# A gated residual stack: weight parts, float32 down products and wider gate operands in the second half

## The chip, the cores and the metric

The kernel runs on one core of a Trainium2 chip. The metric is the device time of one execution in microseconds. TensorE multiplies, ScalarE (ACT) evaluates functions and copies, VectorE (DVE) and GpSimd (POOL) do elementwise work, SyncE (SP) issues the loads.

## The reference, cut

Eight blocks act one after another on x, 8 sequences of 128 rows of width 256; each adds a gated branch of the layer norm of x:

```python
x = x + tanh(g_xattn[0]) * L0_xattn(layernorm(x), ctx, ...)   # linear attention, gated
x = x + tanh(g_ffn[0])   * L0_ffn(layernorm(x), ...)          # 8 low-rank experts, top 2
x = x + tanh(g_xattn[1]) * L1_xattn(layernorm(x), ctx, ctx)   # attention over widths, 8 heads
x = x + tanh(g_ffn[1])   * L1_ffn(layernorm(x), ...)          # 2 shared + 16 routed experts, top 4
x = x + tanh(g_xattn[2]) * L2_xattn(layernorm(x), ctx, mask)  # masked attention
x = x + tanh(g_ffn[2])   * L2_ffn(layernorm(x), ...)          # gated feed forward
x = x + tanh(g_xattn[3]) * L3_xattn(..., layernorm(x), ctx)   # exponential-decay scan
x = x + tanh(g_ffn[3])   * L3_ffn(layernorm(x), ...)          # 8 low-rank adapters, top 2
```

The gated feed forward is, with 704 hidden units:

```python
g = einsum('th,ih->ti', xf, gate_w) * gate_s
u = einsum('th,ih->ti', xf, up_w) * up_s
out = einsum('ti,hi->th', silu(g) * u, down_w) * down_s
```

## The kernel before

X stays in SBUF as eight blocks of 128 rows, two groups of four (g = 0, 1). Each engine has its own instruction list, written out by hand in order, and the lists meet in semaphores; `second_half` (L1973) is the list for the last five blocks.

Accurate products are made of fp32r parts: a value is split in a high part (ScalarE copies it to fp32r) and a low part (a subtraction on POOL for weights, on VectorE for activations), and `three_products` (L1042) issues low x high, high x low, high x high.

**Experts** (`Experts`, L1059). 47 loads of a 128x512 chunk: 3 shared ones, then 22 chunks of routed experts for group 0 and the same 22 for group 1. An item i is one chunk for one group, its load is i + 3. For each, ScalarE's `high_part` (L1177) and POOL's `low_part` (L1162) make the parts, in 4 buffers, so that the high part of a load waits for the `second` of the item 4 before. TensorE runs `first(i)` (six products over 512 columns) and then `second(i - 2)` (twelve over 256); `first(i)` waits for the low part of its load. ScalarE's relu, VectorE's multiplication by the gates (L1284), ScalarE's high part (L1231) and VectorE's low part (L1287) lie between them. Ahead of the items, `tensor_head` (L1336) turns the gates to 18 rows (16 routed and 2 shared), spreads them over 128 rows with the selectors `sel` (L1333, `spread_gates`) and adds the biases `b2` (L1378): plain float32 products in which 18 rows of the array are used. In `first_adapters` the eight-row weights and `up_bias` (L700) do the same with 8 rows.

**The interleaved part.** While items 22 to 43 run, the masked attention (`MaskedAttention`) of group 0 and the transposes for the feed forward of group 0 are threaded in, and the parts of its weights are made: `scale_down` (L1568, POOL, multiplies the down columns by `down_s` in place), `high_part` (L1575, ScalarE, waits for `scale_down`), `low_part` (L1579, POOL), all on six 128x768 chunks with three load buffers. On POOL, parts 0, 1 and 2 stand behind the expert low parts of loads 37, 39 and 42 (L2012); on ScalarE they stand behind items 33, 35 and 38 (L2046), so behind the high parts of loads 38, 40 and 43. Chunks 4 and 5 keep their parts where the experts' parts are, and SP issues their loads only behind `load_rows`, which waits for all expert products (L1998).

**Feed forward** (`GatedFeedForward`, L1510). Item k is a chunk of a group, 12 in all. `first(k)`: twelve products over 512 columns (gate half, then up half). `scalar_front` (tanh of the gate half, scaled copy of the up half), `vector_front` (two VectorE operations, giving `gated`), `scalar_back` (ScalarE, high part of `gated`), `vector_back` (VectorE, low part), `second(k)`: twelve products over 256 columns. The attention of group 1 is threaded into items 0 to 5, the scan's exponents (`tensor_exponents`, L1750), scans and fractions (`vector_fraction`, L1791) into items 6 to 11. Every norm is statistics and means on VectorE, then on POOL an addition of epsilon (L205, L1025) and a power (L207, L1027), then the scaling on VectorE.

## Time and profile before

| | us |
|---|---|
| median of 3 runs | 513.38 (511.09 to 516.57) |
| profiled execution, its own time | 509.75 |
| its span | 507.6 |
| TensorE busy | 416.3 (82%) |
| VectorE busy | 341.1 (67%) |
| ScalarE busy | 220.4 (43%) |
| POOL busy | 164.4 (32%) |

The mean granted clock of TensorE over the span was 0.918 of full speed. Full speed is 2.4 GHz, the lower level 1.2 GHz. The page's chain that ended last is 39% TensorE, 29% VectorE, 12% issue, 10% ScalarE, 5% POOL and 4% DMA. Times of instructions overlap a little, since matmuls are pipelined; the starts of neighbours give the rate. By stage: attention and adapters to 86 us, attention over widths to about 190, expert head to 217, expert group 0 to 282, group 1 with the masked attention threaded in to 361, feed forward to 449, the rest of the scan and the adapters to the end.

### The profile page before, as it was taken

The numbers are of one execution on the slowest core, as the hardware profiler recorded it, in microseconds if no ns is written. First come the engines' busy times: TensorE is split into PE (matmuls) and PEld (weight loads), VectorE is DVE, ScalarE is ACT, GpSimd is POOL, SyncE is SP. The second block draws the span as 40 slices with busy tenths as digits, with TensorE's granted clock in tenths as the row PEclk, the third lists the DMA queues.
The fourth block names the chain that finished last, engine by engine and source line by source line (L and its number), as shares of the span: only waits on it lengthen the run. The fifth ranks groups of instructions, "written<-read, shape, count | busy, mean of one in ns | idle before, by whom it ended". The sixth has DMA issues, their size and how long they took to land.

```text
span 507.6 us, 7240 instructions
## 1 busy us (share of the span) xinstructions
PE 416.3 (82%) x2652; PEld 315.8 (62%) x2652; DVE 341.1 (67%) x688; ACT 220.4 (43%) x369; POOL 164.4 (32%) x165
## 2 busy tenths in 40 slices
PE   4999686589998978999999999777969689727365
PEld 1566453355554557689999788667858568615354
DVE  2635886757888935157676876466565855997984
ACT  1542023247765553266666466455344324301112
POOL 1100103967573101244444555557150000215000
PEclk9999999559999989789999999899989889978679
DMA  8700010112120100122325322220010000000002
GB/s 251 228 1 1 18 67 0 43 46 81 45 75 33 65 0 22 43 62 85 102 85 170 103 72 83 74 63 23 12 55 1 2 0 1 0 0 0 1 6 78
DMA packets 15705, 26.59 MB, mean 52 GB/s; under 512 B 2378, under 2 KB 6710, under 8 KB 15670
## 3 DMA queue, kind: packets, MB, share of 16 engines
q1 hardware_dynamic: 15670, 26.13, 16.6%
q8 instruction: 21, 0.34, 0.3%
q14 instruction: 14, 0.11, 0.1%
HBM read 25.01 MB, written 1.05 MB: 51 GB/s over the span
## 4 chain that ended last, share of the span: by engine, by line
PE 39%; DVE 29%; issue 12%; ACT 10%; POOL 5%; DMA 4%; SPq 1%; DVEq 0%; ACTq 0%; POOLq 0%
DVE arena_f L1284 5%; PE banks L1045 4%; ACT arena_r L1231 4%; PE banks L1047 4%; PE banks L1046 4%; PE banks L441 3%; PE banks L980 3%; PE banks L462 3%; DVE arena_f L1802 3%; DVE arena_f L829 2%; DMA arena_r<-arena_r 2%; DVE xn_all L1033 2%; PE banks L939 2%; DVE xn_all L194 2%; PE banks L960 1%
## 5 line engine op out<-in xcount | busy, mean ns | idle before, releaser
L1164 POOL TENSOR_TENSOR arena_r<-arena_f,arena_r 128x512 fp32r<-128x512 f32 x47 | 64.7, 1377 | 88.9 <-ACT arena_r L1180 88.8
L1045 PE MATMUL banks<-arena_r 128*128 128x256 f32 x248 | 72.4, 292 | 12.3 <-DVE arena_r L1654 8.3
L1045 PE MATMUL banks<-xt_hi,arena_r 128*128 128x512 f32 x148 | 64.2, 434 | 12.0 <-POOL arena_r L1164 7.1
L1287 DVE TENSOR_TENSOR arena_r<-arena_f,arena_r 128x512 fp32r<-128x512 f32 x44 | 49.2, 1117 | 35.5 <-ACT arena_r L1231 35.5
L1046 PE MATMUL banks<-arena_r 128*128 128x256 f32 x248 | 71.0, 286 | 0.0
L1047 PE MATMUL banks<-arena_r 128*128 128x256 f32 x248 | 70.9, 286 | 0.0
L1047 PE MATMUL banks<-xt_hi,arena_r 128*128 128x512 f32 x148 | 61.0, 412 | 0.0
L1046 PE MATMUL banks<-xt_lo,arena_r 128*128 128x512 f32 x148 | 60.7, 410 | 0.0
L1045 PEld LDWEIGHTS banks<-arena_r 128*128 128x128 f32 x248 | 48.5, 195 | 17.0 <-DVE arena_r L1654 9.6
L1284 DVE TENSOR_TENSOR arena_f<-arena_f 128x512 f32<-128x512 f32 x44 | 35.1, 797 | 25.1 <-ACT arena_f L1226 24.8
L829 DVE TENSOR_REDUCE arena_f<-banks 128x4 f32<-128x1024 f32 x32 | 38.6, 1215 | 16.7 <-PE banks L939 16.5
L1046 PEld LDWEIGHTS banks<-arena_r 128*128 128x128 f32 x248 | 48.4, 195 | 2.3
L1047 PEld LDWEIGHTS banks<-arena_r 128*128 128x128 f32 x248 | 48.3, 195 | 0.0
L894 ACT ACTIVATE arena_f<-banks 128x1024 f32<-128x1024 f32 x32 | 32.9, 1027 | 24.0 <-PE banks L960 23.7
L1045 PEld LDWEIGHTS banks<-xt_hi,arena_r 128*128 128x128 f32 x148 | 29.5, 199 | 21.7 <-POOL arena_r L1164 9.1
L786 POOL TENSOR_TENSOR arena_r<-arena_f,arena_r 16x1024 fp32r<-16x1024 f32 x16 | 37.8, 2361 | 16.0 <-ACT arena_r L880 15.0
L1180 ACT ACTIVATE arena_r<-arena_f 128x512 fp32r<-128x512 f32 x47 | 29.6, 631 | 23.2 <-PE banks L1047 23.1
L1231 ACT ACTIVATE arena_r<-arena_f 128x512 fp32r<-128x512 f32 x44 | 27.5, 624 | 22.8 <-DVE arena_f L1284 22.7
L1226 ACT ACTIVATE arena_f<-banks,l1f_b 128x512 f32<-128x512 f32 x44 | 30.0, 682 | 11.6 <-PE banks L1047 11.6
L980 PE MATMUL banks<-arena_f 128*32 128x256 f32 x512 | 34.8, 392 | 0.0
L1047 PEld LDWEIGHTS banks<-xt_hi,arena_r 128*128 128x128 f32 x148 | 29.2, 198 | 7.1
L1046 PEld LDWEIGHTS banks<-xt_lo,arena_r 128*128 128x128 f32 x148 | 29.7, 200 | 5.0 <-issue 0.5
(237 smaller groups left out, 763.0 us busy)
## 6 DMA issues: line engine op xcount, KB each, us to landing
arena_f<-in_l1f_w SPq DMA_DIRECT2D x47, 256.0 KB, 2.6
arena_f<-in_l1a_k SPq DMA_DIRECT2D x8, 512.0 KB, 3.7
arena_f<-in_l2f_w SPq DMA_DIRECT2D x6, 384.0 KB, 4.3
CT<-in_ctx_t SPq DMA_DIRECT2D x2, 512.0 KB, 6.0
X<-in_x SPq DMA_DIRECT2D x2, 512.0 KB, 7.9
CN<-in_ctx SPq DMA_DIRECT2D x1, 1024.0 KB, 11.5
out_x<-X SPq DMA_DIRECT2D x2, 512.0 KB, 2.9
arena_f<-in_l0a_w SPq DMA_DIRECT2D x1, 768.0 KB, 8.4
```

The costliest lines, as they stand in the source:

```text
L786: pool.tensor_tensor(k_stack[b % KRING][rows, :, :], k_raw[b % 2][rows, :, :], f(k_stack[b % KRING][rows, :, :]), ALU.subtract).then_inc(k ...
L829: dve.reduce_max(out[:, q, :, :], by_head(score_banks[score_slot[i]]), AX_X).then_inc(max_ready, 1)
L894: act.activation(probs[:, t % PB, :, :, :], by_head(lowered_banks(t)), ACT.Exp, scale=0.25).then_inc(exp_ready, 1)
L980: mm = pe.matmul(bank[2 * HD * r:2 * HD * (r + 1), kind * D:(kind + 1) * D], lhs, probs[:, t % PB, a, c, :], start=half == 0 and kind == 0 ...
L1045: pe.matmul(out, ll, rh, start=start, stop=False, skip_group_check=True)
L1046: pe.matmul(out, lh, rl, start=False, stop=False, skip_group_check=True)
L1047: return pe.matmul(out, lh, rh, start=False, stop=stop, skip_group_check=True)
L1164: pool.tensor_tensor(self.w_lo[load % self.PARTS][:, :], self.w[load % self.WRING][:, :], f(self.w_hi[load % self.PARTS][:, :]), ALU.subtr ...
L1226: act.activation(self.quarter(self.hidden, i), in_blocks(self.item_bank(i)[:, :], G), ACT.Relu, bias=self.b1[:, c:c + 1]).then_inc(self.h_ ...
L1231: act.activation(self.quarter(self.h_hi, i), self.quarter(self.gated, i), ACT.Copy).then_inc(self.h_hi_ready, 1)
L1284: dve.tensor_tensor(self.quarter(self.gated, i), self.quarter(self.hidden, i), self.spread[n][:, self.side(g), :], ALU.mult).then_inc(self ...
L1287: dve.tensor_tensor(self.quarter(self.h_lo, i), self.quarter(self.gated, i), f(self.quarter(self.h_hi, i)), ALU.subtract).then_inc(self.h_ ...
```

## The change

1. The feed forward's down products are plain float32: `gated` goes to TensorE as it is, in two buffers, against `down`, six new 128x256 tiles that `scale_down` writes. `scalar_back`, `vector_back` and their buffers go. Only the 512 input columns of a chunk are split, so all six chunks' parts fit beside the experts' and `high_part` waits for the load alone.
2. POOL's feed-forward parts stand behind the expert low parts of loads 39, 41, 44 in place of 37, 39, 42, one place behind ScalarE's order; the loads of chunks 4 and 5 are issued behind expert loads 44 and 46, ahead of `load_rows`.
3. The feed forward's transposes of group 0 come two items later (TensorE and ScalarE behind item 40, VectorE behind 41); those of group 1 stand ahead of `second(5)`.
4. The lists of ScalarE and VectorE are rewritten around it; `scalar_front(4)` now stands ahead of the attention's `scalar_probs(1)`.
5. Gates, selectors and biases have 128 rows, the rest zeros (POOL memsets, padded inputs).
6. The addition of epsilon moves from POOL to VectorE in every norm.

```diff
@@ Norm.piece_moments, and likewise GroupNorm.moments
+        cols = self.columns(n)
+        dve.wait_ge(self.mv, self.xn_at(self.pieces[n][-1] + 1))
+        dve.tensor_scalar(m.veps[:, cols], m.mv[:, cols, 1], LN_EPS, None, ALU.add).then_inc(self.veps, 1)
@@ first_adapters
-    up_bias = m.sb("l0f_up_bias", [E, D])
+    up_bias = m.sb("l0f_up_bias", [P, D])
-    weight_t = per_group([E, G, P])
+    weight_t = per_group([P, G, P])
+        for g in range(NG):
+            pool.memset(weight_t[g][:, :, :], 0.0).then_inc(cleared, 1)
@@ Experts
-        self.gates_t = m.work([GE, NB, P])
+        self.gates_t = m.work([P, NB, P])
-        self.b2 = m.sb("l1f_b2", [GE, D])
-        self.sel = m.sb("l1f_sel", [GE, 2, P])
+        self.b2 = m.sb("l1f_b2", [P, D])
+        self.sel = m.sb("l1f_sel", [P, 2, P])
+        pool.wait_ge(self.m.x_done, self.m.x_at(self.stage - 1, NB))
+        pool.memset(self.gates_t[:, :, :], 0.0).then_inc(self.cleared, 1)
@@ GatedFeedForward
-        down = self.w[c % self.WRING][:, self.IN:self.COLS]
-        pool.tensor_tensor(down, down, self.out_scale[:, :], ALU.mult).then_inc(self.scaled, 1)
+        pool.tensor_tensor(self.down[c][:, :], self.w[c % self.WRING][:, self.IN:self.COLS], self.out_scale[:, :], ALU.mult).then_inc(self.scaled, 1)
     def high_part(self, act, c):
-        act.wait_ge(self.scaled, c + 1)
-        act.activation(self.w_hi[c][:, :], self.w[c % self.WRING][:, :], ACT.Copy).then_inc(self.w_hi_ready, 1)
+        act.wait_ge(self.w_in[c % self.WRING], 16 * (c // self.WRING + 1))
+        act.activation(self.w_hi[c][:, :], self.w[c % self.WRING][:, 0:self.IN], ACT.Copy).then_inc(self.w_hi_ready, 1)
     def second(self, pe, k):
-        pe.wait_ge(self.h_lo_ready, k + 1)
+        pe.wait_ge(self.scaled, c + 1)
+        pe.wait_ge(self.gated_ready, k + 1)
         for j in range(G):
-            mm = three_products(pe, self.acc(G * g + j), (self.h_hi[k % 2][:, j, :], self.h_lo[k % 2][:, j, :]), (self.w_hi[c][:, down], self.w_lo[c][:, down]), c == 0 and j % 2 == 0, last)
+            mm = pe.matmul(self.acc(G * g + j), self.gated[k % 2][:, j, :], self.down[c][:, :], start=c == 0 and j % 2 == 0, stop=last, skip_group_check=True)
@@ sync
-            elif load == 42:
-                ff.weights(sp, 3)
+            elif load in (42, 44):
+                ff.weights(sp, load // 2 - 18)
+        ff.weights(sp, 5)
         sc.load_rows(sp, ex.used, ALL_USED)
-        ff.weights(sp, 4)
-        ff.weights(sp, 5)
@@ gpsimd
-            elif load in (37, 39):
-                ff.low_part(pool, (load - 37) // 2)
+            elif load in (39, 41):
+                ff.low_part(pool, (load - 39) // 2)
             elif load == 42:
                 ff.norm.gpsimd(pool, 0)
+            elif load == 44:
                 ff.low_part(pool, 2)
-            elif load == 44:
+            elif load == 45:
                 ff.scale_down(pool, 3)
@@ scalar
             elif i == PASS + 16:
+                ff.high_part(act, 2)
+            elif i == PASS + 18:
                 ff.scalar_rows(act, 0)
-                ff.high_part(act, 2)
-            elif i == PASS + 19:
+            elif i == PASS + 20:
                 ff.high_part(act, 3)
         ff.scalar_front(act, 0)
-        act.wait_ge(ex.used, ALL_USED)
-        ff.scalar_back(act, 0)
...
         ff.scalar_front(act, 3)
         ma.scalar_exps(act, 1)
-        ff.scalar_back(act, 3)
+        ff.scalar_front(act, 4)
         ma.scalar_probs(act, 1)
@@ vector (behind item 5)
         ff.update(dve, 0)
+        ff.vector_rows(dve, 1)
         sc.norm.moments(dve, 0)
-        ff.vector_rows(dve, 1)
...
         ff.vector_front(dve, k + 5)
-        ff.vector_back(dve, k + 5)
-        sc.vector_p(dve, 1)
+        sc.vector_fraction(dve, 1)
         ff.update(dve, 1)
         sc.norm.moments(dve, 1)
-        sc.vector_fraction(dve, 1)
+        sc.update(dve, 0)
         sc.norm.scale(dve, 1)
-        sc.update(dve, 0)
@@ tensor
-            elif i == PASS + 16:
+            elif i == PASS + 18:
                 ff.tensor_turn(pe, 0)
...
         ff.second(pe, 4)
+        ff.tensor_turn(pe, 1)
         ff.second(pe, 5)
-        ff.tensor_turn(pe, 1)
```

## Rows read from the trace of the kernel before

**Rows 1.** Busy time by stretch: from:to, length, engines busy (x instructions), PEclk, DMA share, GB/s.

```profile
0.00:60.00 60.00, 48.47 (x189) 28.86 (x190) 30.87 (x105) 18.12 (x40) 4.44 (x16) 1.00 0.32 102
...
209.00:219.00 10.00, 10.00 (x20) 5.25 (x19) 2.31 (x3) 2.45 (x4) 0.90 (x2) 0.51 0.09 28
219.00:282.00 63.00, 63.00 (x402) 57.15 (x401) 44.47 (x48) 41.80 (x68) 31.09 (x24) 1.00 0.37 111
...
321.00:326.00 5.00, 3.98 (x15) 3.40 (x16) 1.26 (x2) 1.20 (x2) 2.66 (x2) 0.66 0.44 122
...
361.00:408.00 47.00, 36.85 (x201) 32.05 (x200) 31.25 (x75) 18.71 (x35) 9.62 (x12) 0.92 0.06 19
408.00:449.00 41.00, 34.37 (x184) 27.73 (x183) 28.31 (x36) 13.95 (x22) 2.66 (x2) 0.97 0.00 0
449.00:508.00 59.00, 31.78 (x144) 24.96 (x144) 45.81 (x112) 9.09 (x24) 10.47 (x14) 0.75 0.06 18
```

**Rows 2.** Chain of waits, feed forward: start us, us, what (x instructions).

```profile
360.67 0.12 PE banks L1047
360.79 0.23 PE banks L1045
...
390.64 1.73 PE banks L1492 x8
```

**Rows 3.** Timeline of TensorE around the gates: start us, us, engine, line, operation.

```profile
206.15 3.96 PE L1378 MATMUL banks<-l1f_b,arena_f 18*128 18x256 f32 x16
210.03 0.80 PE L1045 MATMUL banks<-xt_hi,arena_r 128*128 128x512 f32 x1
...
212.89 3.78 PE L1333 MATMUL banks<-arena_f,l1f_sel 18*128 18x512 f32 x4
```

**Rows 4.** Groups of instructions, 300 to 405 us: busy us, mean ns, idle before.

```profile
L1180 ACT ACTIVATE arena_r<-arena_f 128x512 fp32r<-128x512 f32 x13 | 8.2, 631 | 6.5 <-PE banks L1047 6.5
...
L1635 ACT ACTIVATE arena_f<-banks,l2f_factors 128x512 f32<-128x512 f32 x6 | 4.1, 686 | 2.8 <-PE banks L1047 2.8
```

**Rows 5.** Timeline of POOL in the second expert group; brackets give idle before, releaser.

```profile
313.80 1.29 POOL L1164 TENSOR_TENSOR arena_r<-arena_f,arena_r 128x512 fp32r<-128x512 f32 x1 [1.08 <-ACT arena_r L1180]
318.49 1.81 POOL L1581 TENSOR_TENSOR arena_r<-arena_f,arena_r 128x768 fp32r<-128x768 f32 x1 [3.40 <-ACT arena_r L1577]
320.26 3.40 POOL L1164 TENSOR_TENSOR arena_r<-arena_f,arena_r 128x512 fp32r<-128x512 f32 x2
...
336.98 0.68 POOL L1025 TENSOR_SCALAR group_veps<-group_mv 128x4 f32<-128x4 f32 x1
```

**Rows 6.** Timeline of TensorE there, the four holes.

```profile
322.02 0.80 PE L1045 MATMUL banks<-xt_hi,arena_r 128*128 128x512 f32 x1 [3.79 <-POOL arena_r L1164]
...
331.81 0.51 PE L1045 MATMUL banks<-xt_hi,arena_r 128*128 128x512 f32 x1 [0.64 <-POOL arena_r L1164]
...
340.25 1.09 PE L1055 MATMUL banks<-const,xn_all 128*128 128x128 f32 x8 [2.52 <-DVE xn_all L1033]
...
346.82 0.50 PE L1045 MATMUL banks<-xt_hi,arena_r 128*128 128x512 f32 x1 [2.65 <-POOL arena_r L1164]
```

**Rows 7.** Chain of waits, feed forward group 0.

```profile
365.42 4.55 DMA arena_f<-in_l2f_w
...
376.49 1.96 PE banks L1055 x8
...
407.52 0.80 PE banks L1045
```

**Rows 8.** Chain of waits, group 1 and the tail.

```profile
435.49 3.36 DVE arena_f L1802
...
457.85 1.71 PE banks L1759 x8
...
465.37 1.11 POOL group_veps L1025
```

**Rows 9.** Busy time by stretch, behind the first adapters' gates.

```profile
80.00:84.00 4.00, 3.19 (x11) 1.46 (x10) 3.33 (x10) 2.40 (x4) 0.37 (x1) 1.00 0.00 0
```

## What the change should do to the time

> **What bounds the kernel now.** I read the stretches first, the granted clock beside the busy time, because a share over the whole span mixes parts with different limits. [rows 1] show three kinds of stretch. From 219 to 282 us (first expert group) TensorE is busy in all 63.0 us at full clock: it is the bound, and only less TensorE work would help. From 209 to 219 it is busy in all 10.0 us too, but at a granted clock of 0.51, so half of its work there is slow. From 321 on it has holes: 10.2 us of 47 idle in 361 to 408, 6.6 of 41 in 408 to 449, with the clock below 1 on top (0.92, 0.97), and from 449 on it is idle 27 us of 59 while VectorE is busy 45.8.
>
> Next come lengths of one thing, from the chain of waits [rows 2]. An fp32r product over 512 columns takes 0.23 us, over 256 columns 0.12; four plain float32 products over 256 columns are eight instructions and take 1.73. So `first` of the gated feed forward (12 of 512) is 2.8, its `second` (12 of 256) is 1.43, and an expert item (6 and 12) is 2.82.
>
> Then TensorE's timeline for the holes, and for each hole the engine it names. I cost the change in six parts, A to F, against the profiled execution (span 507.6, its own time 509.75, which is 3.6 under the median of 513.38).
>
> **A. Gates on 128 rows.** [rows 3] show the stretch behind the gates: the 18-row products L1378 x16 take 3.96, then six 512-column products begin at 210.03 and last to 212.89 (2.86 where 1.4 is the full-clock price), and L1333 x4, 1024 float32 columns of 18 rows, takes 3.78 where such columns take 1.73 [rows 2]. The engine was busy throughout, and the clock fell to half in that stretch, while 0 to 60 us, with holes and plain float32 on 128 rows, was granted 1.00 [rows 1]. The only thing unlike the rest is the 18 rows. I take it that products using few rows count as little work for the clock, and that 128 rows keep it up. At full clock: L1378 0.5 less (eight products at 1.73 for four), `first(1)` 1.5 less, the second spread 1.8 less (0.2 of it is overlap), the next `first` 1.4 less as the one before it, 5.2 in all. Not all is free: before `first(3)` come, behind the second spread, ScalarE's copy of it (estimated at 1.0 from 0.69 for half the columns), relu 0.69 and high part 0.63 [rows 4], and POOL's low part 1.3 [rows 5], 3.8 with the hops, against 2.8 of TensorE work: a wait of 1.0. I take 4.2; ends 0 and 5.2. The price of padding: three memsets on POOL while it has nothing else, three loads of 128 KB at the start, needed 60 us later or more, all hidden; instructions and columns on TensorE stay the same.
> The Trainium skill ("TensorE: Matmul & The Clock Gate", section "HAM oscillation — how this bites in real kernels") has it that pauses of the engine bring the clock down and unbroken work keeps it up. By that rule the padding changes nothing here and A is 0; the trace disagrees, since [rows 3] have no pause in front of the fall. Rival 1 is that case.
>
> **B. Second expert group, 282 to 361.** Holes of TensorE [rows 6]: 3.79 at 322.02, 0.64 at 331.81, 2.65 at 346.82, each released by POOL L1164, and 2.52 at 340.25, released by VectorE's rows. POOL's rows [rows 5] say why: the 128x768 low part of the feed forward (1.81 at 318.49, after 3.40 of idle waiting for ScalarE) stands in POOL's queue ahead of an expert low part whose input ScalarE made earlier, so POOL and behind it TensorE wait for ScalarE. With POOL's parts in ScalarE's order nothing blocks. The part itself shrinks to 128x512, 1.3 us as L1164 at 313.80. In the steady loop an expert low part is done 2.1 us after the `second` that frees its buffer (0.07 + 0.63 on ScalarE, 1.3 on POOL) and is wanted 2.82 after it, so 0.7 us of room; a 1.3 us part pushes the next low part to 2.1 + 1.3 = 3.4 against 2.82 + 0.7 = 3.5. It fits alone. Where VectorE works at the same time POOL's parts take 1.7 to 1.8 (the x2 at 320.26), and then each of the three is up to 0.4 late, 1.0 in all. The hole at 340.25 goes since the transposes come two items (5.6 us) later, while the 1/std they hang on comes sooner (0.68 us of POOL at 336.98 moves to VectorE). The half clock behind the first hole (321 to 326 at 0.66 [rows 1]) gives 1.7. Sum 3.79 + 0.64 + 2.65 + 2.52 + 1.7 = 11.3, less 1.0: 10.3. Ends: 6 (the parts stall at one of the two later places, and the first clock fall stays) and 11.8.
>
> **C. Feed forward, group 0.** Before, `first(0)` begins at 360.79 [rows 2] and `first(6)` at 407.52: 46.7. In the chain [rows 7] stands the load of the fifth weight chunk, 365.42 for 4.55, issued only once every expert product is done; behind it POOL's scaling, ScalarE's high part, VectorE, the rows of the attention's second group and, at 376.49, transposes at half clock (1.96). After the change that load is issued some 20 us sooner and costs nothing. I lay the new queue out, with `first` 2.8 and `second` 1.73, from `first(0)` = 0. TensorE: `second(43)` to 4.2, `first(1)` to 7.0, `second(0)` to 8.7, `first(2)` to 11.5. VectorE: `vector_front(0)` to 5.1, expert update to 6.5, moments to 8.6, POOL's power to 9.7, `vector_front(1)`, rows to 11.3, so the transposes at 11.5 find them (12.2 where POOL slows VectorE: a wait of 0.7). Then `second(1)` to 14.1, scores 15.8, `first(3)` 18.6, `second(2)` 20.3, a wait of 0.5 for the exponentials, the probabilities' transposes 21.6, `first(4)` 24.4. Here is a **new wait**: ScalarE now has `scalar_front(4)` ahead of `scalar_probs(1)`, and `front(4)` ends only after `first(4)`; TensorE's next is `tensor_out(1)`. One activation of 0.69 [rows 4], a copy of 0.6 and the hops: 1.5 us. Then out 27.7, `second(3)` 29.4, `first(5)` 32.2, `second(4)` 34.0, transposes 34.9, `second(5)` 36.6. `first(6)` needs `vector_rows(1)`, behind two updates that wait for `second(5)`: 38.8. That is 2.2 of waiting, where 2.8 was. In all 38.8 against 46.7, 7.9 less. Float32 down products cost TensorE 0.3 x 6 = 1.8 in it, and are counted; what they drop, an activation and a subtraction per item, only shortens a latency that `first` covers. Ends: 5.5 (VectorE slowed by POOL, the clock falling behind the 2.2 wait as it did behind 2.81) and 9.5.
>
> **D. Feed forward, group 1, to the third exponents.** Before: from 407.52 to their products at 457.85 [rows 8], 50.3. Laid out from `first(6)` = 0: `second(6)` 7.3, exponents(0) (2048 float32 columns, twice the 1.73, 3.5) 10.8, `first(8)` and `second(7)` 15.3, exponents(1) 18.8, then `first`/`second` in turn to `first(11)` 30.6, `second(10)` 32.3; `vector_front(11)` 32.9. TensorE has no hole over 0.7; `vector_fraction(0)` with its 3.36 reciprocal [rows 8] fits between two fronts. Then VectorE alone: fraction(1) 5.4, feed-forward update 1.5, moments 2.0, scan update 1.6, scale 1.4: 44.8. The exponents' products start right behind it, at 45.0, at half clock as before (L1759 x8 in 1.71). 5.3 less; the ends, 2.5 and 7, are one stall more of 2.7 us, or no clock lost behind 407.52 (1.6) on top.
>
> **E. Tail.** At 465.37 [rows 8] POOL's addition takes 1.11 because VectorE scans beside it, and the power and VectorE's scale wait for it. Moved to VectorE it is some 0.2 long. 1.1 less, and 0.3 more for two additions on VectorE's own path: 0.8, ends 0.3 and 1.3. **F. Other norms.** POOL's addition is 0.23 to 0.68, with VectorE 0.2: I take 0.3 less; ends -0.5 and 1.0.
>
> Sum: 4.2 + 10.3 + 7.9 + 5.3 + 0.8 + 0.3 = 28.8. 509.75 - 28.8 = 481.0 against that execution; against the median 513.38 - 28.8 = 484.6. I forecast 485.0.
>
> **Rivals.** 1: The rows don't matter to the clock (the fall has another cause). A is 0: 488.8. For it: the clock is 1.00 in 80 to 84 us [rows 9], where 8-row products alternate with full ones; against it: those were mixed, and in [rows 3] few-row products run 3.96 us unbroken. 2: POOL stays the bound among the items: ScalarE's and POOL's extra parts meet VectorE's, and each of the six parts costs a lateness near the 0.7 us of room plus a clock fall. B is 5: 489.9. For it: POOL's parts at 1.7 to 1.8; against: from 219 to 282 POOL is busy 31.1 of 63 only. 3: The two handoffs in C (transposes at 11.5, 34.0) come late, so that holes of about 3 us and two clock falls stay: C 3.5, D 3: 491.3. For it: margins of 0.2 and 0.7 us. 4, on the other side: the float32 down products bring the clock to half in the whole feed forward. Place: 361 to 449. Price: 12 x (2.8 + 1.73) + 13 of other products at half clock, 67 us more; from 29 us of lost time on (29 us of full-clock work done at half) the kernel is slower; fully so, 552. Against it: 0 to 60 us is float32 at 1.00 [rows 1].
>
> **Chances.** Forecast 0.57, rival 1 0.17, rival 2 0.12, rival 3 0.10, rival 4 0.04. A measurement of this kernel can tell about 1% from no change. All cases but the fourth are over 1% faster (under 508.2); with what a combination of the first three may do, faster 0.95, same 0.03, slower 0.02. Adding all low ends of the terms gives 500, all high ends 478; neither is likely at once, and executions of before spread by -2.3 and +3.2. Range 477 to 496.
>
> **What would show it.** A: clock at 1.00 between 204 and 220, second L1333 x4 near 2. B: no POOL-released hole over 1 us on TensorE between 300 and 350. C: no l2f_w load on the chain; a hole of 1.5 ahead of L1492 in the second half, one near 2.2 ahead of the seventh `first`; 36 to 41 us between `first(0)` and `first(6)`. D: 45 us from the seventh `first` to the third exponents. E: the power right behind POOL's multiply. Wrong would be: a clock of 0.5 in A, float32 down products of 3.4 us, or new holes among the items.

## The result and the profile after

| | before | after |
|---|---|---|
| median (us) | 514.98 (511.09 to 518.98) | 489.89 (489.09 to 494.6) |
| profiled execution, its own time | 509.75 | 489.29 |
| its span | 507.6 | 487.5 |
| TensorE busy | 416.3 | 410.5 |
| VectorE busy | 341.1 | 336.1 |
| ScalarE busy | 220.4 | 210.6 |
| POOL busy | 164.4 | 156.9 |

The ratio is 0.956, 95% interval 0.946 to 0.966: 4.4% faster, inside the range, 4.9 us above the 485.0 forecast. The same stretches as [rows 1], now of the changed kernel:

```profile
0.00:60.00 60.00, 49.86 (x188) 29.51 (x188) 31.02 (x107) 18.11 (x40) 3.67 (x13) 0.97 0.34 108
...
209.00:219.00 10.00, 9.27 (x46) 7.15 (x45) 5.08 (x7) 4.47 (x7) 4.00 (x3) 1.00 0.18 54
219.00:282.00 63.00, 62.15 (x390) 55.08 (x389) 44.57 (x47) 40.77 (x67) 29.17 (x23) 1.00 0.35 107
...
321.00:326.00 5.00, 5.00 (x31) 4.41 (x31) 4.30 (x7) 2.32 (x4) 3.72 (x3) 1.00 0.60 182
...
361.00:408.00 47.00, 41.32 (x200) 33.09 (x199) 30.36 (x68) 16.14 (x31) 5.64 (x8) 1.00 0.00 1
```

The half clock at 209 to 219 is gone, so is the fall behind the hole at 322, and 361 to 408 is at full clock. But 219 to 282, without any hole before, has lost 0.85 us, and 0 to 60 has a fall that the kernel before had not.

In the feed forward the kernel before had three falls of the clock, in these stretches of its trace:

```profile
376.00:381.00 5.00, 4.51 (x26) 4.51 (x27) 3.50 (x6) 3.42 (x6) 2.20 (x3) 0.66 0.00 0
400.00:405.00 5.00, 3.93 (x20) 3.69 (x20) 4.19 (x13) 1.59 (x3) 0.00 (x0) 0.66 0.02 3
407.00:412.00 5.00, 4.48 (x13) 3.57 (x14) 1.84 (x5) 0.69 (x1) 0.73 (x1) 0.66 0.00 0
```

The changed kernel has none from 219 to 431. Its stretch around `first(6)`, for the last of the three:

```profile
392.00:397.00 5.00, 4.40 (x19) 3.59 (x20) 2.56 (x11) 1.38 (x2) 1.01 (x1) 1.00 0.00 0
```

The whole difference can be read off TensorE's timeline as distances between five instructions that both kernels have. The table has them for every kernel of this study, in us; the sum of a row (without the third column, a part of the fourth) is the span. Items are counted from 0 here; the "third" and "34th" item of the expectations are these items 3 and 34. The columns: start to the first spread (L1333 before, L1347 after); from there to the first product of item 3, and to that of item 34; from there to the feed forward's first one, `first(0)`; then to `first(6)`; to the third exponents; to the end. The letters are those of the prediction.

| kernel | start | to item 3 (A) | to item 34 | to first(0) (B) | to first(6) (C) | to exponents 3 (D) | to the end (E) |
|---|---|---|---|---|---|---|---|
| before | 204.3 | 16.51 | 110.81 | 45.49 | 46.89 | 50.12 | 50.0 |
| after | 204.9 | 12.01 | 108.90 | 37.54 | 41.29 | 44.71 | 50.2 |
| a1, gates on 18 rows | 205.0 | 17.82 | 112.61 | 37.56 | 42.98 | 44.72 | 50.2 |
| a5, gates on 64 rows | 204.4 | 12.51 | 109.40 | 37.53 | 41.29 | 46.08 | 49.6 |
| a2, before with 128 rows | 207.6 | 12.01 | 108.68 | 45.38 | 46.83 | 50.07 | 50.0 |
| a3, before, early loads | 206.4 | 19.47 | 114.03 | 47.10 | 45.26 | 51.19 | 50.5 |
| a4, POOL's old order | 208.0 | 12.00 | 108.91 | 45.37 | 41.29 | 44.74 | 50.2 |
| b5, split kept | 207.3 | 12.02 | 108.91 | 37.53 | 46.26 | 49.98 | 50.2 |
| b6, split beside | 205.4 | 12.01 | 108.90 | 37.54 | 44.97 | 47.11 | 51.7 |
| b1, X updates later | 206.1 | 12.01 | 107.12 | 37.54 | 42.96 | 44.71 | 50.2 |
| b2, POOL around first(0) | 205.8 | 12.01 | 108.90 | 37.53 | 38.95 | 46.28 | 50.2 |
| b3, two handoffs | 205.2 | 12.01 | 108.88 | 37.52 | 38.54 | 44.75 | 49.8 |
| b4, powers first | 207.7 | 12.01 | 108.89 | 36.64 | 41.28 | 44.72 | 50.7 |
| c1, all six | 205.8 | 12.01 | 106.81 | 36.62 | 36.21 | 44.72 | 48.5 |

Two things are to be seen in the table itself. A stretch that an edit does not touch repeats to some 0.05 us (37.53, 37.54, 37.56), or is 1.3 to 1.7 us longer in one execution (41.29 and 42.96, 44.71 and 46.28). Each of these is a fall of TensorE's clock: over the 5 us concerned it is 0.66 in a1 and b1 (C), 0.66 in a5 and 0.73 in b2 (D), and 1.00 in the changed kernel. So an effect of 1 us is read in its stretch, where the medians, whose executions spread over 5 us, can't show it. And the start varies from 204.4 to 208.0 among the changed kernel and those built on it, which do the same work there but for padding.

After against before: start +0.5, A -4.5, items 3 to 34 +2.6, B -7.95, C -5.6, D -5.4, E +0.2, in all -20.1 us of span.

TensorE around the gates, to be held against [rows 3] (the second L1347 is the second spread):

```profile
204.87 1.88 PE L1347 MATMUL banks<-arena_f,l1f_sel 128*128 128x512 f32 x4
206.59 3.62 PE L1392 MATMUL banks<-l1f_b,arena_f 128*128 128x256 f32 x16
211.44 1.88 PE L1347 MATMUL banks<-arena_f,l1f_sel 128*128 128x512 f32 x4
```

1.88 for 3.78. What gave most of the 2.6 back behind it is on VectorE, in its timeline of the items that follow:

```profile
217.30 0.74 DVE L1304 SCALAR_TENSOR_TENSOR X<-xn_all,tg,X 128x512 f32<-128x512 f32 x1
217.96 1.78 DVE L1298 TENSOR_TENSOR arena_f<-arena_f 128x512 f32<-128x512 f32 x1
...
221.04 0.74 DVE L1304 SCALAR_TENSOR_TENSOR X<-xn_all,tg,X 128x512 f32<-128x512 f32 x1
221.71 1.78 DVE L1298 TENSOR_TENSOR arena_f<-arena_f 128x512 f32<-128x512 f32 x1
...
230.85 0.68 DVE L1298 TENSOR_TENSOR arena_f<-arena_f 128x512 f32<-128x512 f32 x1
```

POOL's timeline at the same time, with the low parts of the experts' weights:

```profile
217.52 1.67 POOL L1175 TENSOR_TENSOR arena_r<-arena_f,arena_r 128x512 fp32r<-128x512 f32 x1 [0.70 <-ACT arena_r L1193]
221.57 1.36 POOL L1175 TENSOR_TENSOR arena_r<-arena_f,arena_r 128x512 fp32r<-128x512 f32 x1 [2.38 <-ACT arena_r L1193]
```

The gates' multiplication L1298, 0.68 alone, takes 1.78 where POOL's low part begins just ahead of it (0.1 to 0.4 us); with the update of X (L1304, items 0 to 3) in front, VectorE needs 3.75 per item and TensorE waits for it. The spacings from item 3 to item 8 are 2.93, 3.18, 3.75, 3.69 and 2.94 for 2.83, 2.35 in all.

The holes of TensorE in B and C, which answer to [rows 6] to [rows 8]:

```profile
329.87 0.38 PE L1055 MATMUL banks<-arena_r 128*128 128x256 f32 x1 [1.40 <-DVE arena_r L1301]
...
337.43 0.38 PE L1055 MATMUL banks<-arena_r 128*128 128x256 f32 x1 [1.30 <-DVE arena_r L1301]
...
343.07 0.50 PE L1055 MATMUL banks<-xt_hi,arena_r 128*128 128x512 f32 x1 [0.24 <-POOL arena_r L1175]
...
365.14 1.09 PE L1065 MATMUL banks<-const,xn_all 128*128 128x128 f32 x8 [2.13 <-DVE xn_all L1043]
...
379.28 1.99 PE L1506 MATMUL banks<-CN,arena_f 128*128 128x256 f32 x8 [1.26 <-ACT arena_f L1501]
...
392.60 0.49 PE L1055 MATMUL banks<-xt_hi,arena_r 128*128 128x512 f32 x1 [2.11 <-DVE xt_lo L1614]
```

POOL is gone as a releaser but for 0.24, and VectorE has taken its place. One more hole in B, 0.65 at 349.76, is not new; the kernel before has this line:

```profile
359.10 0.38 PE L1045 MATMUL banks<-arena_r 128*128 128x256 f32 x1 [0.71 <-DVE arena_r L1287]
```

Behind the 1.40 stand 3.6 us of VectorE's work, the attention's update and the moments; behind the 1.30 its scaling, which waited for POOL's power first. VectorE's lines, then POOL's:

```profile
324.25 1.65 DVE L1521 SCALAR_TENSOR_TENSOR X<-banks,arena_f,X 128x256 f32<-128x256 f32 x4
...
333.03 2.35 DVE L1043 TENSOR_SCALAR xn_all<-X,group_mv,group_rstd 128x256 f32<-128x256 f32 x4 [0.91 <-POOL group_rstd L1037]
```

```profile
331.53 1.47 POOL L1037 TENSOR_TENSOR group_rstd<-group_veps,const 128x4 f32<-128x4 f32 x1
```

For the 2.13, VectorE's line in its timeline, the scaling of the attention's rows:

```profile
361.27 3.81 DVE L1043 TENSOR_SCALAR xn_all<-X,group_mv,group_rstd 128x256 f32<-128x256 f32 x4 [0.17 <-POOL group_rstd L1037]
```

And POOL's timeline around it:

```profile
359.84 1.40 POOL L1037 TENSOR_TENSOR group_rstd<-group_veps,const 128x4 f32<-128x4 f32 x1 [7.83 <-DVE group_veps L1032]
361.21 1.29 POOL L1592 TENSOR_TENSOR arena_r<-arena_f,arena_r 128x512 fp32r<-128x512 f32 x1
362.46 0.78 POOL L1584 TENSOR_TENSOR arena_f<-arena_f,l2f_out_scale 128x256 f32<-128x256 f32 x1
363.20 1.30 POOL L1592 TENSOR_TENSOR arena_r<-arena_f,arena_r 128x512 fp32r<-128x512 f32 x1
```

Three POOL instructions run beside the scaling, which takes 3.81 where it takes 1.38 alone, and POOL had stood idle for 7.83 just before.

### The profile page after: what moved, and what is told of

It is laid out like the page before. It is cut to its first block, busy times and chain, and to the rows that moved or that the text cites. A ratio compares the mean times of both kernels' runs of the same rounds, so it can differ in the third digit from the quotient of the medians.

```text
span 487.5 us, 7113 instructions
## 1 busy us (share of the span) xinstructions
PE 410.5 (84%) x2604; PEld 311.8 (64%) x2604; DVE 336.1 (69%) x693; ACT 210.6 (43%) x357; POOL 156.9 (32%) x151
## 4 chain that ended last, share of the span: by engine, by line
PE 46%; DVE 32%; issue 8%; ACT 7%; DMA 3%; POOL 2%; SPq 1%; DVEq 0%; ACTq 0%
PE banks L1055 6%; PE banks L1057 6%; PE banks L1056 6%; DVE arena_f L1298 5%; PE banks L447 3%; PE banks L1634 3%; PE banks L990 3%; PE banks L468 3%; DVE xn_all L202 2%; ACT arena_r L1245 2%; DVE xn_all L1043 2%; DVE arena_f L1804 2%; DVE arena_f L839 2%; DMA arena_r<-arena_r 2%; PE banks L949 2%
## 5 line engine op out<-in xcount | busy, mean ns | idle before, releaser
L1175 POOL TENSOR_TENSOR arena_r<-arena_f,arena_r 128x512 fp32r<-128x512 f32 x47 | 63.6, 1353 | 94.3 <-ACT arena_r L1193 94.2
L1301 DVE TENSOR_TENSOR arena_r<-arena_f,arena_r 128x512 fp32r<-128x512 f32 x44 | 46.5, 1056 | 33.5 <-ACT arena_r L1245 33.5
L1055 PE MATMUL banks<-xt_hi,arena_r 128*128 128x512 f32 x148 | 63.6, 429 | 5.5 <-DVE xt_lo L1614 2.1
L1055 PE MATMUL banks<-arena_r 128*128 128x256 f32 x200 | 57.4, 287 | 7.2 <-DVE arena_r L1301 5.8
L1057 PE MATMUL banks<-xt_hi,arena_r 128*128 128x512 f32 x148 | 59.0, 399 | 0.0
L1056 PE MATMUL banks<-xt_lo,arena_r 128*128 128x512 f32 x148 | 58.9, 398 | 0.0
L1057 PE MATMUL banks<-arena_r 128*128 128x256 f32 x200 | 56.5, 282 | 0.0
L1056 PE MATMUL banks<-arena_r 128*128 128x256 f32 x200 | 56.5, 282 | 0.0
L1298 DVE TENSOR_TENSOR arena_f<-arena_f 128x512 f32<-128x512 f32 x44 | 38.3, 870 | 16.7 <-ACT arena_f L1240 16.7
L1055 PEld LDWEIGHTS banks<-arena_r 128*128 128x128 f32 x200 | 38.0, 190 | 11.9 <-DVE arena_r L1301 8.8
L1056 PEld LDWEIGHTS banks<-arena_r 128*128 128x128 f32 x200 | 38.1, 191 | 1.6
L213 POOL TENSOR_TENSOR rstd<-veps,const 128x4 f32<-128x4 f32 (+2 forms) x9 | 8.5, 940 | 93.1 <-DVE veps L189 93.1
L1057 PEld LDWEIGHTS banks<-arena_r 128*128 128x128 f32 x200 | 38.1, 191 | 0.0
L1055 PEld LDWEIGHTS banks<-xt_hi,arena_r 128*128 128x128 f32 x148 | 28.2, 191 | 14.0 <-POOL arena_r L1175 3.3
L1037 POOL TENSOR_TENSOR group_rstd<-group_veps,const 128x4 f32<-128x4 f32 x8 | 8.9, 1116 | 76.6 <-DVE group_veps L1032 76.6
L1057 PEld LDWEIGHTS banks<-xt_hi,arena_r 128*128 128x128 f32 x148 | 28.2, 191 | 6.8
```

The lines of the kernel that those rows point to most:

```text
L1055: pe.matmul(out, ll, rh, start=start, stop=False, skip_group_check=True)
L1056: pe.matmul(out, lh, rl, start=False, stop=False, skip_group_check=True)
L1057: return pe.matmul(out, lh, rh, start=False, stop=stop, skip_group_check=True)
L1175: pool.tensor_tensor(self.w_lo[load % self.PARTS][:, :], self.w[load % self.WRING][:, :], f(self.w_hi[load % self.PARTS][:, :]), ALU.subtr ...
L1298: dve.tensor_tensor(self.quarter(self.gated, i), self.quarter(self.hidden, i), self.spread[n][:, self.side(g), :], ALU.mult).then_inc(self ...
L1301: dve.tensor_tensor(self.quarter(self.h_lo, i), self.quarter(self.gated, i), f(self.quarter(self.h_hi, i)), ALU.subtract).then_inc(self.h_ ...
```

## The experiments

### The gates' rows: a1, a5, a2

a1 is the changed kernel with the rows undone, a5 has 64, a2 is the kernel before with 128.

```diff
-        self.gates_t = m.work([P, NB, P])
+        self.gates_t = m.work([18, NB, P])
...
-        self.b2 = m.sb("l1f_b2", [P, D])
-        self.sel = m.sb("l1f_sel", [P, 2, P])
+        self.b2 = m.sb("l1f_b2", [18, D])
+        self.sel = m.sb("l1f_sel", [18, 2, P])
...
-        pool.memset(self.gates_t[:, :, :], 0.0).then_inc(self.cleared, 1)
```

> The changed kernel with one part undone: the experts' gates, their selectors and b2 on 18 rows again, and no memset for the padding. Milestone: from the first spread (L1347; its line moves by a few here) to the first product of the third item, 16.5 us in the kernel before and 12.0 in the changed one. Theory 1 (few-row products bring the clock down): the clock goes back to about half behind the 18-row products, the milestone is 16.5, and the second spread takes 3.8 instead of 1.9. Theory 2 (unbroken work keeps the clock up, whatever its rows): 12.0, clock 1.00, no difference. As for the time: in the changed kernel items 3 to 8 gave 2.35 us back, since their updates of X on VectorE met POOL's low parts, so theory 1 expects 2.1 us more than the changed kernel, not 4.5, and items 3 to 8 without that loss.

> The changed kernel with the experts' gates, selectors and b2 padded to 64 rows only. It says whether it is the number of rows that counts. Theory 1a (the share of the 128 rows counts): a clock between the two, the milestone between 12.0 and 16.5 us. Theory 1b (only very few rows are too few): 12.0 as with 128 rows. Theory 2 (rows are of no account): 12.0, and the 18-row kernel beside it 12.0 too.

> The kernel before with this part alone: experts' gates, selectors and b2 on 128 rows. Theory 1: the stretch from 209 to 219 us is granted 1.00 and the milestone goes from 16.5 to 12.0; then items 3 to 8 give 2.3 back, so that the 34th item starts 2.2 earlier; what stands behind (holes released by POOL) is unchanged, so the time is 2 us under the kernel before, 0.4%. Theory 2: no difference in the milestone or the time.

a1: 496.71 us, ratio to before 0.965 (0.959 to 0.972). a5: 492.89, 0.959 (0.951 to 0.967). a2: 511.1, 0.997 (0.992 to 1.002). TensorE's timeline of a1:

```profile
204.98 1.98 PE L1343 MATMUL banks<-arena_f,l1f_sel 18*128 18x512 f32 x4
206.80 4.21 PE L1388 MATMUL banks<-l1f_b,arena_f 18*128 18x256 f32 x16
213.80 3.78 PE L1343 MATMUL banks<-arena_f,l1f_sel 18*128 18x512 f32 x4
```

Its stretch from 209 to 219 us, columns as in [rows 1]:

```profile
209.00:219.00 10.00, 10.00 (x21) 5.29 (x20) 1.97 (x3) 2.13 (x4) 1.26 (x1) 0.53 0.10 28
```

Same instructions, same columns, no pause of the engine (busy 10.00 of 10.00, against 9.27 in the changed kernel), and 0.53 of the clock against 1.00: the rows in use decide. In a2 the milestone falls from 16.51 to 12.01 as in the changed kernel. 64 rows keep the clock up too (12.51, and 1.00 granted in 209 to 219 us; the second spread takes 1.91 up to the next product where it takes 1.32 with 128 rows, for which I have no reason), so theory 1b holds and not the share of rows. The Trainium skill ("TensorE: Matmul & The Clock Gate", section "HAM oscillation — how this bites in real kernels") puts falls down to pauses; by that rule a1 would have kept its clock, and the measurement decides.

What the part is worth in all is less than in its stretch. Up to item 34 it is 110.81 - 108.68 = 2.1 us in the kernel before (2.2 expected) and 112.61 - 108.90 = 3.7 in the changed one (2.1 expected; a1's low clock lasted 1.3 us longer than that of before, 17.82 for 16.51). With 18 rows the low clock spread the items so far apart that POOL and VectorE did not meet: a1's spacings behind item 4 are all 2.83. The time of a1 lies further off (its span is 5.5 us over the changed kernel's), since to these 3.7 comes a fall of the clock of 1.7 in C.

### POOL's order among the expert items: a4

```diff
-            elif load in (39, 41):
-                ff.low_part(pool, (load - 39) // 2)
+            elif load in (37, 39):
+                ff.low_part(pool, (load - 37) // 2)
             elif load == 42:
                 ff.norm.gpsimd(pool, 0)
-            elif load == 44:
                 ff.low_part(pool, 2)
-            elif load == 45:
+            elif load == 44:
                 ff.scale_down(pool, 3)
```

> The changed kernel with POOL's queue of the second expert group as before: the feed forward's low parts behind loads 37, 39 and 42, scaling of the fourth chunk behind 44; ScalarE's and all other queues as changed, and the part 512 columns wide. Theory (POOL's parts ahead of ScalarE's order block the queue): the holes of TensorE that POOL releases come back, about 3.8, 0.6 and 2.6 us near 322, 332 and 347, less 0.5 each for the narrower part, with a fall of the clock behind the first, so the stretch from the 34th item to the feed forward's first is 52 to 54 us instead of 45.5, and the time 6 to 8 us above the changed kernel. Rival (the order is of no account, the narrower part did it): 46 to 47 us there, and 0 to 1 us in all.

The expectation's levels are wrong: 45.5 is the stretch of the kernel before, and that of the changed one is 37.5. Its differences can be judged. 499.19 us, ratio 0.970 (0.963 to 0.977); the stretch is 45.37, 7.8 over the changed kernel's, where 6.5 to 8.5 more was said. No other stretch moves but the start, 3.1 longer in the profiled execution; the median is 9.3 us over the changed kernel's, where 6 to 8 was said. The holes, in TensorE's timeline:

```profile
323.06 0.50 PE L1055 MATMUL banks<-xt_hi,arena_r 128*128 128x512 f32 x1 [3.04 <-POOL arena_r L1175]
...
345.73 0.79 PE L1055 MATMUL banks<-xt_hi,arena_r 128*128 128x512 f32 x1 [4.55 <-POOL arena_r L1175]
```

They are two and not three, the second longer than said, and the clock fell behind each (0.77 in 321 to 326, 0.50 in 345 to 350). The instructions are the same, 512 columns wide in both, so the order of one queue decides: undone, it costs all but 0.1 us of what B had won. That the narrower part and the later transposes gain nothing beside this order does not mean that they gain nothing with the new one, which was not tried.

### The load of the fifth chunk: a3

The edit is the sync part of the change, on the kernel before.

> The kernel before with one thing alone: SP issues the feed forward's fifth and sixth weight chunks as in the changed kernel (the fifth behind expert load 44, the sixth ahead of the scan's rows) and no longer behind the last expert product. Theory (the load of the fifth chunk stood on the path of the feed forward's group 0, 4.55 us of it): the load is gone from the chain of waits, and the stretch from the first to the seventh first product of the feed forward, 46.9 us before, gets shorter; how much tells what share of the 5.6 us won there is the load's: 3 to 5 if it is most, under 1 if scaling, high part and the two handoffs between the engines were as late without it. Time 3 to 4 us under the kernel before by the first, the same by the second.

514.92 us, ratio 1.000 (0.994 to 1.005). The load is gone from the chain, and C is 45.26 for 46.89: 1.6, between the two cases. Of it 1.0 is the hole ahead of the transposes (3.43 for 4.45), most of the rest the last hole, ahead of `first(6)` (2.10 for 2.81). In the first of them, without the load, stands VectorE's scaling, 3.26 for 1.38 when it is alone. This kernel's profiled execution had more low clock in other stretches (19.47, 47.10, 51.19), so its time alone says little.

### The dropped split: b5, b6

b5 is the changed kernel with ScalarE's high part and VectorE's subtraction of `gated` kept, 12 of each, and waited for; nobody reads their results. In b6 TensorE doesn't wait for them, and waits for `gated_ready` as in the changed kernel.

```diff
     def second(self, pe, k):
-        pe.wait_ge(self.gated_ready, k + 1)
+        pe.wait_ge(self.h_lo_ready, k + 1)
...
+    def scalar_back(self, act, k):
+        act.wait_ge(self.gated_ready, k + 1)
...
+        act.activation(self.h_hi[k % 2][:, :, :], self.gated[k % 2][:, :, :], ACT.Copy).then_inc(self.h_hi_ready, 1)
+    def vector_back(self, dve, k):
+        dve.wait_ge(self.h_hi_ready, k + 1)
...
+        dve.tensor_tensor(self.h_lo[k % 2][:, :, :], self.gated[k % 2][:, :, :], f(self.h_hi[k % 2][:, :, :]), ALU.subtract).then_inc(self.h_lo_ready, 1)
```

> The changed kernel with the two instructions per chunk of the gated feed forward kept that the float32 down products made needless: ScalarE's high part and VectorE's subtraction of the gated values (128x512 each, into their own buffers), and the down product waits for the second of them, as before. The products themselves stay plain float32, so the output is the same. Theory 1, as the prediction had it (what is dropped only shortens a latency that the next first product covers): at most 1 us in all between the first first product and the third exponents (86.0 us in the changed kernel). Theory 2 (the time won in the feed forward is that of ScalarE and VectorE, 12 x 0.63 and 12 x 0.69 us, plus the wait for them at each handoff): 4 to 8 us longer there, with holes of TensorE ahead of the scores, the seventh first product and the third exponents.

> As the kernel with the split kept (ScalarE's high part and VectorE's subtraction of the gated values, 12 of each), but the down product no longer waits for them: TensorE goes on as soon as the gated values are there, and the split is work beside it that nobody reads. That kernel lost 5.0 us between the first and the seventh first product and 5.3 from there to the third exponents (46.3 and 50.0 against 41.3 and 44.7). Theory 1 (the loss is TensorE's wait for the two instructions): both stretches go back to 41.3 and 44.7, within 1. Theory 2 (the loss is VectorE's queue, which stands 0.70 us waiting for ScalarE and works 0.69 us more per chunk, while it is the engine the end of both stretches hangs on): the second stays at 49 to 50, and the first at 44 to 46.

b5: 501.12 us, ratio 0.973 (0.966 to 0.979), C 46.26 and D 49.98: 5.0 and 5.3 more, over the 4 to 8 expected. That is all but 0.8 us of what C and D had won. b6: 498.94, 0.973 (0.965 to 0.981), C 44.97, D 47.11: 3.7 and 2.4 more.

Falls of the clock are part of these. In C both kernels have one: from the transposes to `first(3)` it is 6.04 in b5 and 6.05 in b6, for 4.36, so 1.7. In D b5 alone has one: `first(6)` and `first(7)` take 7.41, for 5.87 in the changed kernel and 5.86 in b6, so 1.5, and the hole ahead of them is 2.11 in all three. The stretches, b5 first, then b6, columns as in [rows 1]:

```profile
400.00:405.00 5.00, 5.00 (x15) 3.97 (x16) 1.77 (x9) 1.08 (x2) 1.01 (x1) 0.66 0.00 0
```

```profile
396.00:401.00 5.00, 4.22 (x18) 3.45 (x19) 2.91 (x12) 1.38 (x2) 1.01 (x1) 1.00 0.01 2
```

Without the falls the split costs 7.0 of the 10.2, inside the 4 to 8: 1.3 in C and 1.3 in D are TensorE's wait (b5 against b6), 2.0 and 2.4 the longer queues (b6 against the changed kernel). So neither theory alone holds. TensorE in b5:

```profile
368.86 1.09 PE L1064 MATMUL banks<-const,xn_all 128*128 128x128 f32 x8 [3.45 <-DVE xn_all L1042]
369.79 3.21 PE L1634 MATMUL banks<-arena_f 128*128 128x256 f32 x8
...
395.89 1.97 PE L1634 MATMUL banks<-arena_f 128*128 128x256 f32 x8 [1.71 <-DVE arena_r L1657]
```

and VectorE in b5, in D, where L1657 is the subtraction:

```profile
427.98 0.69 DVE L1666 TENSOR_TENSOR arena_f<-banks,arena_f 128x512 f32<-128x512 f32 x1
429.37 0.69 DVE L1657 TENSOR_TENSOR arena_r<-arena_f,arena_r 128x512 fp32r<-128x512 f32 x1 [0.70 <-ACT arena_r L1652]
```

Each chunk costs VectorE 0.70 of standing and 0.69 of work, 1.4 us, with fractions and scans queued behind; the third exponents come when VectorE is through.

### Six orders: b1, b2, b3, b4, and together in c1

Waits of the changed kernel are traced to six orders and tried in four kernels: b1 and b2 change one order each, b3 and b4 two.

```diff
@@ b1, Experts.vector_item
-        if i < NB // 2:
-            two = slice(2 * i, 2 * i + 2)
+        if 8 <= i < 8 + NB // 2:
+            two = slice(2 * (i - 8), 2 * (i - 8) + 2)
@@ b2, gpsimd
-        ma.norm.gpsimd(pool, 1)
         ff.low_part(pool, 4)
         ff.scale_down(pool, 5)
+        ma.norm.gpsimd(pool, 1)
+        pool.wait_ge(m.rows[1], ma.norm.rows_at(G))
         ff.low_part(pool, 5)
@@ b3, scalar
+        ma.scalar_probs(act, 1)
         ff.scalar_front(act, 4)
-        ma.scalar_probs(act, 1)
@@ b3, vector
+        ff.vector_rows(dve, 1)
         ff.update(dve, 0)
-        ff.vector_rows(dve, 1)
@@ b4, gpsimd
-            elif load in (39, 41):
-                ff.low_part(pool, (load - 39) // 2)
-            elif load == 42:
+            elif load == 39:
+                ff.low_part(pool, 0)
+            elif load == 41:
+                ff.low_part(pool, 1)
                 ff.norm.gpsimd(pool, 0)
...
+        ad.norm.gpsimd(pool, 0)
         sc.gpsimd_weighted(pool, 2)
-        ad.norm.gpsimd(pool, 0)
```

> The changed kernel with the four updates of X on VectorE (the adding of the normed rows, 128x512 each) moved from expert items 0 to 3 to items 8 to 11. Theory (VectorE's updates there meet its multiplications that POOL's low parts lengthen, 1.78 us for one of 0.68, and TensorE waits for VectorE): items 3 to 8 go back from spacings of 3.2 to 3.8 us to 2.83 or near, the ninth item starts 2.0 to 2.4 us earlier counted from the first spread, items 8 to 11 keep their 2.82, and the time is 2 us under the changed kernel. Rival (POOL against VectorE alone makes the items late, the updates are of no account): no difference.

b1: 490.18 us, ratio 0.952 (0.944 to 0.961). Up to item 9 it is 2.2 us less, the spacings from item 4 to item 13 are all 2.83. The theory holds. To item 34 it is 107.12 for 108.90, 1.8 less: the spacings from item 13 to item 16 are 2.88, 3.14 and 2.94, 0.47 over, behind one L1298 of 1.79 beside POOL at 247.51, right after the last moved update. So the new place is not free either. The time shows nothing, since in C the clock fell (42.96 for 41.29) behind a hole of 2.12 us, behind which it stayed at full in the changed kernel. TensorE's timeline of b1:

```profile
364.61 1.16 PE L1065 MATMUL banks<-const,xn_all 128*128 128x128 f32 x8 [2.12 <-DVE xn_all L1043]
365.56 3.55 PE L1634 MATMUL banks<-arena_f 128*128 128x256 f32 x8
```

The stretch behind the hole in b1, columns as in [rows 1]:

```profile
365.00:370.00 5.00, 5.00 (x25) 4.31 (x24) 0.84 (x2) 1.08 (x2) 0.00 (x0) 0.66 0.01 3
```

The same stretch of the changed kernel:

```profile
366.00:371.00 5.00, 5.00 (x34) 4.51 (x32) 1.59 (x3) 1.08 (x2) 0.00 (x0) 1.00 0.02 3
```

> The changed kernel with POOL's queue around the start of the feed forward in another order: the fifth low part and the sixth scaling ahead of the power for the attention's second norm, and the sixth low part behind VectorE's scaling of the rows (a wait for them). Theory (the scaling of xn_all, 3.8 us instead of 1.4, is slowed by three POOL instructions beside it, and makes the hole of 2.13 us ahead of the attention's second transposes): the scaling takes 1.3 to 1.6 us, the hole goes, the stretch from the first to the seventh first product is 39.2 instead of 41.3 us, and the time is 2 us shorter. Rival (the fifth low part then waits for ScalarE and holds the power back): the hole stays or grows.

b2: 489.26 us, ratio 0.951 (0.943 to 0.958). The scaling takes 1.38, the hole is gone, C is 38.95 for 41.29: 2.3, for 2.1 expected. VectorE's line of it:

```profile
362.23 1.38 DVE L1043 TENSOR_SCALAR xn_all<-X,group_mv,group_rstd 128x256 f32<-128x256 f32 x4 [0.18 <-POOL group_rstd L1037]
```

Here D took 1.6 more, by a fall of the clock (0.73 in 393 to 398), so again the time hides it.

> The changed kernel with two neighbours swapped in the feed forward's group 0: on ScalarE the copy of the attention's probabilities (ma.scalar_probs(1)) ahead of the fifth front instead of behind it, and on VectorE the rows of group 1 (ff.vector_rows(1)) ahead of the update of group 0 instead of behind it. Theory (the two waits that the prediction placed there, 1.26 us ahead of the attention's out products and 2.11 us ahead of the seventh first product, hang on these two orders and not on the work): the first goes to 0, the second to 0.5 or less, since the update (1.6 us) is all that stands between; the stretch from the first to the seventh first product is 38.2 to 38.7 us instead of 41.3, unless the clock falls behind another hole (1.6 us more then). Nothing is given back behind it. Rival (the power and the scaling for the scan's first rows then come later and hold the exponents): up to 1.5 us given back between the seventh first product and the third exponents.

b3: 487.35 us, ratio 0.944 (0.940 to 0.948). C 38.54, D 44.75: 2.75 won, nothing given back. Both waits went; 0.75 came in ahead of the transposes, which now come sooner than VectorE's scaling, and 0.33 ahead of `second(5)`, sooner than its gated values.

> The changed kernel with two powers moved ahead on POOL: that of the adapters' first norm ahead of the scan's third pair of multiplications (its input is there at 439.1 us, POOL takes it up at 446.5), and that of the feed forward's first norm from behind expert load 42 to behind the feed forward's second low part. Theory (a power that is ready stands behind work that waits or runs long): in the tail VectorE's scaling starts right behind its scan, 2.1 us sooner, and takes 1.4 to 3.2 us, so that the last exponents to the end take 46 to 48 us instead of 50.2; in the expert group the hole of 1.30 us near 337 shrinks to 0.4 or less. Together 3 to 5 us. Rival (VectorE's chain behind it waits for the multiplications instead): the tail stays at 49 to 50.

b4: 491.07 us, ratio 0.951 (0.947 to 0.954). The hole near 337 shrinks from 1.30 to 0.39 and B by 0.9. In the tail the power runs 7.3 us sooner, counted from the exponents, and the scaling starts right behind the scan, but takes 4.2 for 3.18, with three of POOL's multiplications beside it in place of two; it ends 1.1 us earlier (12.2 for 13.4), and TensorE's next products start 1.1 earlier. Then products near the end ran at half clock (3.44 us for 1.89), and the tail was 50.7. Of 3 to 5 us, 2.0 are there; the tail's total, over the rival's 49 to 50, is due to the clock and not to the rival's wait.

> All six orders together on the changed kernel: the X updates at items 8 to 11, POOL's fifth low part and sixth scaling ahead of the attention's power and the sixth low part behind the scaled rows, both swaps of the two handoffs, both powers ahead. If the stages are independent (their gains are read in different stretches), the sum counts: 2.2 for the items, 2.3 for the rows' scaling, 1.26 and 1.6 for the handoffs, 0.9 and 2 to 4 for the powers, 10 to 12 us, so a time of 478 to 480 against 490. If the gains hang together (a hole filled in one place opens at the next), 4 to 7. A clock fall more or fewer is 1.6 us either way.

c1: 480.75 us (479.63 to 482.71), ratio 0.931 (0.928 to 0.934) against the kernel before, where the changed kernel has 0.956. Item 34 comes 2.1 earlier, B is 0.9 shorter, C 5.1, the tail 1.7, in all 9.8, and the start 0.9 longer. The stages are nearly independent: 9.8 of the expected 10 to 12. All of C's three big holes are gone at once.

## Why the prediction was right, and where it was wrong

- **A.** Right in cause and size: 4.5 for 4.2, a wait of 0.73 for 1.0, a1 and a2 both confirm it. Rival 1 (488.8) fell. What failed is that the sum took the 4.2 won at `first(3)` as kept: 2.6 went back in the items behind it, 2.35 of it by item 8, in a collision of VectorE and POOL that the low clock had kept apart (b1). No term stood for it.
- **B.** Right in cause (a4), mis-sized: 7.95 for 10.3. The step "each of the three is up to 0.4 late, 1.0 in all" priced POOL's lateness, which made 0.24, and not VectorE's queue, whose moments and scaling made 1.40 and 1.30: 2.9 where 1.0 was. Of the 1.30, 0.91 was a wait for POOL's power, and b4 leaves 0.39. Rival 2's 489.9 is the measured median, but by accident, its mechanism isn't there.
- **C.** 5.6 for 7.9. The two waits set at 1.5 and 2.2 measured 1.26 and 2.11, and b3 shows that they hung on the orders named. The step that failed is "the transposes at 11.5 find them (12.2 where POOL slows VectorE: a wait of 0.7)": the wait was 2.13, because the scaling took 3.81 and not 1.4 (b2). That is rival 3's mechanism at one of its two places.
- **C and D, the reason.** The length of D was right, 44.7 for 45.0. But the sentence that what the float32 down products drop "only shortens a latency that `first` covers" was wrong: b5 puts the two instructions back and loses 10.2 of the 11.0 us that C and D won, 7.0 by the split and 3.2 by two falls of the clock, of which one came behind a longer hole (3.45 for 2.13) and the other behind an equal one. D's layout came out right since it left the split out; why it was shorter than before was told wrongly. Early loads alone are worth 1.6 (a3).
- **The clock in C and D.** Three falls of the kernel before did not come again, up to 1.7 us each by the 0.66 over 5 us and less where TensorE stood meanwhile: some 4.5 of the 11.0, an estimate from these stretches. The prediction set the one behind 407.52 (1.6) on top of D's 5.3, but its layout of D is at full clock, so the 5.3 held it already. That no fall came at all was in part luck: with the same instructions and a hole as long ahead, D took 46.3 in b2 and 46.1 in a5, and C 43.0 in a1 and b1.
- **Rival 4** fell: L1634 x8 has 1.89, spacing 1.73, at a clock of 1.00 in 361 to 408.
- **E and F.** 0.8 and 0.3 less were forecast, 0.2 and 0.5 more measured. In the tail the moved addition is 6 us earlier, counted from the exponents, but the power stood on POOL behind a multiplication of 2.16 us that waits for the exponents: its input was there at 439.1, it began at 446.47. The step named only the addition, not what stood ahead of the power. The start's 0.5 lies within its own spread.

Against the sum of 28.8, the shortfall of 8.7 us of span is 2.6 (items) + 2.35 (B) + 2.3 (C) + 1.8 (E and F), less 0.3 (A) and 0.1 (D).

## What to carry to other kernels

Where an engine is sped up, list what its neighbours now do at the same time: at three of the places where gain went missing a VectorE instruction took two to three times as long beside POOL. Moving one of the two in its queue cured the scaling ahead of the transposes fully (b2) and the items for the most part (b1); in the tail the moved scaling took longer still and yet ended 1.1 us earlier (b4). A latency counts as hidden only if the queue behind it on every engine is short: put the dropped work back and look. When it is back, look at the clock too before you call the whole difference its price: of b5's 10.2 us, 3.2 were falls. Read an effect of 1 to 2 us in its own stretch between two instructions that both kernels have, not in the total.

## What the runs showed of the hardware

- 18 rows: TensorE busy without a pause, granted clock 0.53 (a1); 64 rows: 1.00; 128 rows: 1.00. What lies between 18 and 64 wasn't tried.
- A hole of 2.1 us was followed by a fall of the clock in one execution (b1, 0.66 over the next 5 us, 1.7 us lost) and not in another (1.00) with the same instructions around it. So too the hole of 2.11 ahead of `first(6)`: a fall in a5, b2 and b5, none in the changed kernel, a1 and b6. Such falls, 1.3 to 1.7 us each, are what most of the spread of a stretch behind the start consists of.
- VectorE beside POOL: a 128x512 multiplication of two SBUF operands 1.78 for 0.68, the scaling of four 128x256 tiles 3.81 for 1.38. The Trainium skill ("SBUF — State Buffer", section "Who interferes with whom") says that a VectorE instruction with two SBUF inputs contends with a GpSimd instruction that reads SBUF, and calls the ports that the two share an exclusive lock; the trace agrees, since each L1298 of over 1 us ends 0.53 to 0.55 us after a POOL instruction that had begun ahead of it. The scaling has 1.38 again in b2, which takes POOL's three instructions from beside it.
